# LSTM gate biases: from bf16 products on TensorE to scaled columns that ScalarE writes into the accumulation banks

## What was changed

For the pairs 2 to 15 of L1 and L3 ScalarE writes the bias into the bank, as a column for each gate, repeated over the pair's 128 columns, in two halves of 256 columns. The columns come with the small inputs and VectorE scales them once. TensorE's bias products stay for pairs 0 and 1 of both LSTMs and for the tanh recurrence, and so does the split of `gate_bias` on GpSimd. The loops of ScalarE, VectorE and TensorE are written from another point of the turn, and some neighbours in them change places.

```diff
@@ -44,7 +44,7 @@
     EARLY = 8
     LAST_TURN = 6
     TOP = 14
-    LAST_X3 = 0
+    LAST_X3 = 3
 
     ctx = ExitStack()
     with ctx:
@@ -59,10 +59,11 @@
         qT = sb("qT", [D, B * S])
         kT = sb("kT", [D, B * S])
         v_tok = sb("v_tok", [P, NG, D])
-        small = sb("small", [P, 2 * B + 6])
+        small = sb("small", [P, 2 * B + 6 + NW])
         condT = small[:, 0:B]
         condT_jg = small[:, B:2 * B]
         BQ1, BK1, BQ2, BK2, ALPHA, BV = (small[:, 2 * B + i:2 * B + i + 1] for i in range(6))
+        bias_columns = small[:, 2 * B + 6:2 * B + 6 + NW]
         wqk = sb("wqk", [D, 2, D])
         wv = sb("wv", [D, 4, D])
         ones = sb("ones", [P, P])
@@ -88,6 +89,7 @@
         upf = sb("upf", [P, 1], i32)
         gb_in = sb("gb_in", [96, 3, D])
         gb_rest = sb("gb_rest", [64, 3, D])
+        bias_scaled = sb("bias_scaled", [D, NW])
         gate_bias = sb("gate_bias", [96, 3, D], bf16)
 
         class Lstm:
@@ -107,6 +109,7 @@
                 self.igfc_r, self.c_r = sem(f"ig_fc{n}_ready"), sem(f"c{n}_ready")
                 self.hhi_r, self.h_r, self.hlo_r = sem(f"hhi{n}_ready"), sem(f"h{n}_ready"), sem(f"hlo{n}_ready")
                 self.sum_r = sem(f"x_after{n}_ready")
+                self.bias_r, self.o_r = sem(f"bias{n}_in_psum"), sem(f"o{n}_ready")
 
         bank = [ctx.enter_context(nc.psum_tensor(f"bank{i}", [P, 512], f32)) for i in range(8)]
         L1, L3 = Lstm(1, W1, 0, 0, 7), Lstm(3, W3, 1, 2, 6)
@@ -145,7 +148,7 @@
         scale_chain, up_ready, scale_ready = sem("scale_chain"), sem("up_ready"), sem("scale_ready")
         wxs_ready, whi_ready, wlo_ready = sem("WXs_ready"), sem("WHhi_ready"), sem("WHlo_ready")
         gb_chain, state_zero = sem("gate_bias_chain"), sem("cell_state_zeroed")
-        last_sum = sem("last_residual_sum")
+        last_sum, bias_ready = sem("last_residual_sum"), sem("bias_columns_scaled")
         pre2, h2hi_r, h2_r, h2lo_r, sum2_r = (sem("preact2_ready"), sem("hhi2_ready"), sem("h2_ready"),
                                               sem("hlo2_ready"), sem("x_after2_ready"))
 
@@ -255,10 +258,10 @@
                                         ALU.add).then_inc(L3.sum_r, 1)
 
             for k in range(NP + 1):
+                if 0 <= k - 2 < NP - 1:
+                    sum3(k - 2)
                 if k < NP:
                     sum1(k)
-                if 0 <= k - 1 < NP - 1:
-                    sum3(k - 1)
 
             pool.wait_ge(L3.h_r, S - 1)
             nc.gpsimd.tensor_tensor(x_run[:, S - 2, :], x_run[:, S - 2, :], L3.h[:, (S - 2) % 4, :],
@@ -361,7 +364,23 @@
                 if not 0 <= t < S:
                     return
                 bk, s = L.banks[(t // 2) % 2], t % 2
-                nc.scalar.activation(L.gates[:, 2:3, :], pair_cols(bk, 2, 3, s), ACT.Sigmoid, scale=unscale)
+                nc.scalar.activation(L.gates[:, 2:3, :], pair_cols(bk, 2, 3, s), ACT.Sigmoid,
+                                     scale=unscale).then_inc(L.o_r, 1)
+
+            def bias(L, p, half):
+
+                if not 2 <= p < NP:
+                    return
+                if p == 2 and half == 0:
+                    act.wait_ge(bias_ready, 1)
+                if half == 0:
+                    act.wait_ge(L.if_r, 2 * p - 2)
+                else:
+                    act.wait_ge(L.o_r, 2 * p - 2)
+                g0 = L.w0 + 2 * half
+                nc.scalar.activation(bank[L.banks[p % 2]][:, 2 * half * PB:(2 * half + 2) * PB].rearrange("p (g n) -> p g n", g=2),
+                                     bias_scaled[:, g0:g0 + 2].unsqueeze(2).to_broadcast([D, 2, PB]),
+                                     ACT.Copy).then_inc(L.bias_r, 1)
 
             def rnn_cols(t):
                 return bank[RNN_BANK + (t // 2) % 2][:, (t % 2) * B:(t % 2 + 1) * B]
@@ -385,28 +404,32 @@
                     return
                 nc.scalar.activation(h2hi[:, :], rnn_cols(t), ACT.Tanh, scale=unscale).then_inc(h2hi_r, 1)
 
-            for k in range(0, NP + 3):
+            for k in range(-2, NP + 2):
                 a = 2 * k
-                rnn_high(a - 3)
-                i_f(L1, a - 1)
-                g(L1, a - 1)
-                o(L1, a - 1)
-                tanh_c(L3, a - 5)
-                tanh_c(L1, a - 1)
-                i_f(L3, a - 4)
-                g(L3, a - 4)
-                o(L3, a - 4)
-                i_f(L1, a)
-                g(L1, a)
-                tanh_c(L3, a - 4)
-                rnn(a - 2)
-                rnn_high(a - 2)
-                o(L1, a)
                 tanh_c(L1, a)
+                bias(L3, k - 1, 1)
                 rnn(a - 1)
                 i_f(L3, a - 3)
                 g(L3, a - 3)
                 o(L3, a - 3)
+                rnn_high(a - 1)
+                i_f(L1, a + 1)
+                g(L1, a + 1)
+                o(L1, a + 1)
+                tanh_c(L3, a - 3)
+                bias(L3, k, 0)
+                bias(L1, k + 2, 0)
+                tanh_c(L1, a + 1)
+                bias(L1, k + 2, 1)
+                i_f(L3, a - 2)
+                g(L3, a - 2)
+                o(L3, a - 2)
+                i_f(L1, a + 2)
+                g(L1, a + 2)
+                tanh_c(L3, a - 2)
+                rnn(a)
+                rnn_high(a)
+                o(L1, a + 2)
 
 
         @block.vector
@@ -501,6 +524,12 @@
                 dve.wait_ge(up_ready, 1)
                 nc.vector.tensor_scalar(condTs[:, :], condT, upf[:, 0:1].bitcast(f32), None,
                                         ALU.mult).then_inc(cond_ready, 1)
+
+            def scaled_bias_columns():
+                dve.wait_ge(ld_small, 16)
+                dve.wait_ge(up_ready, 1)
+                nc.vector.tensor_scalar(bias_scaled[:, :], bias_columns, upf[:, 0:1].bitcast(f32), None,
+                                        ALU.mult).then_inc(bias_ready, 1)
 
             def weights_low(n):
                 lo, hi = W_PARTS[n]
@@ -597,6 +626,7 @@
             less_first(2)
             reciprocal(3)
             scaled_condition()
+            scaled_bias_columns()
             over_sum(3)
             transposed_close(2)
             less_first(3)
@@ -657,8 +687,18 @@
                 dve.wait_ge(L.h_r, t + 1)
                 nc.vector.tensor_tensor(L.hlo[:, :], L.h[:, t % 4, :], L.hhi[:, :], ALU.subtract).then_inc(L.hlo_r, 1)
 
-            for k in range(-1, NP + 2):
+            for k in range(0, NP + 3):
                 a = 2 * k
+                hidden_low(L3, a - 5)
+                hidden_high(L1, a - 1)
+                hidden(L1, a - 1)
+                hidden_low(L1, a - 1)
+                if k == 1:
+                    residual(2, slice(EARLY, S), x1_ready)
+                cell_terms(L3, a - 4)
+                cell(L3, a - 4)
+                cell_terms(L1, a)
+                hidden_high(L3, a - 4)
                 cell(L1, a)
                 hidden(L3, a - 4)
                 rnn_split(a - 2)
@@ -670,8 +710,8 @@
                     weights_low(1)
                 if k == 1:
                     residual(3, slice(EARLY, S), x1_ready)
+                sum2(a - 1)
                 sum2(a - 2)
-                sum2(a - 1)
                 cell_terms(L3, a - 3)
                 cell(L3, a - 3)
                 rnn_split(a - 1)
@@ -679,16 +719,6 @@
                 hidden_high(L3, a - 3)
                 cell(L1, a + 1)
                 hidden(L3, a - 3)
-                hidden_low(L3, a - 3)
-                hidden_high(L1, a + 1)
-                hidden(L1, a + 1)
-                hidden_low(L1, a + 1)
-                if k == 0:
-                    residual(2, slice(EARLY, S), x1_ready)
-                cell_terms(L3, a - 2)
-                cell(L3, a - 2)
-                cell_terms(L1, a + 2)
-                hidden_high(L3, a - 2)
 
             dve.wait_ge(L3.h_r, S)
             nc.vector.tensor_tensor(x_run[:, S - 1, :], x_run[:, S - 1, :], L3.h[:, (S - 1) % 4, :],
@@ -863,12 +893,12 @@
                     return
                 low_product(rnn_columns(t), W2, h2lo, h2lo_r, t, (0,)).then_inc(pre2, 1)
 
-            def next_bias(L, p, half):
-
-                if 0 < p < NP:
-                    if L is L3 and p == 1:
-                        pe.wait_ge(x1_ready, NC)
-                    bias_half(L, p, half)
+            def second_bias(L):
+
+                if L is L3:
+                    pe.wait_ge(x1_ready, NC)
+                bias_half(L, 1, 0)
+                bias_half(L, 1, 1)
 
             def next_rnn_bias(p):
                 if 0 < p < NP:
@@ -878,6 +908,8 @@
 
             def x_products(L, p, gates):
 
+                if 2 <= p < NP:
+                    pe.wait_ge(L.bias_r, 2 * p - 2)
                 if L is L1 and 0 < p < NP:
                     gates_from_x(L, p, gates)
                 if L is L3 and 0 <= p < NP:
@@ -925,15 +957,25 @@
             pe.wait_ge(x1_ready, 2)
             pe.wait_ge(x1_first, NC - 2)
```

(36 more changed lines are left out.)

## The computation

```python
x = x + L0(cond_1024, x)          # attention, difference of two softmaxes
x = x + L1(x, cond_1024, Wx, Wh, b)   # LSTM
x = x + L2(x, cond_1024, Wx, Wh, b)   # h = tanh(h @ Wh + x @ Wx + b)
x = x + L3(x, cond_1024, Wx, Wh, b)   # LSTM
# an LSTM step:
a = x_t @ Wx + b + h @ Wh             # (64, 4 * 128)
i, f, o = sigmoid(a[:, :128]), sigmoid(a[:, 128:256]), sigmoid(a[:, 256:384])
g = tanh(a[:, 384:])
c = f * c + i * g
h = o * tanh(c)
```

## The kernel as it stood

| | |
|---|---|
| time before, median of 3 runs | 113.59 us (113.27 to 113.89) |
| the profiled execution's own time | 113.3 us |
| its span | 111.5 us |
| busy: PE, VectorE, ScalarE, GpSimd | 91%, 77%, 62%, 28% |
| busy from 38 to 100 us: PE, VectorE, ScalarE | 60.05, 55.51, 42.70 of 62 us |
| chain that ended last: VectorE, PE, ScalarE, issue | 55%, 29%, 8%, 5% |
| bias products of the LSTMs, line 786 | 64, mean 274 ns |
| granted clock over the span | 0.994 |

### One profiled run, no edit

One profiled execution on the slowest core, in us unless ns is written; L12 is line 12 of the kernel. 1 busy time (PEld: TensorE's weight loads), 2 busy tenths in 40 slices (PEclk: granted clock), 3 DMA queues, 4 the chain that ended last, 5 costly groups with the idle time before them and its releaser, 6 DMA issues.

```text
span 111.5 us, 3970 instructions
## 1 busy us (share of the span) xinstructions
PE 101.4 (91%) x1466; PEld 86.1 (77%) x1466; DVE 86.0 (77%) x440; ACT 68.8 (62%) x347; POOL 31.5 (28%) x65
## 2 busy tenths in 40 slices
PE   6999989997989999999999999999999999896850
PEld 2556649996868898988989898898988989684620
DVE  0007997986888898989889898988989889895451
ACT  4174786973356686765768666686765768674420
POOL 7889468500101203031230303203031230303110
PEclk9999999999999999999999999999999999999997
DMA  2889100000000001010001000010010000000000
GB/s 65 250 253 389 67 0 0 0 3 6 0 3 9 0 24 28 1 29 3 24 0 32 24 6 24 0 32 21 3 29 1 24 9 26 24 6 24 0 24 24
DMA packets 4019, 4.13 MB, mean 37 GB/s; under 512 B 448, under 2 KB 3232, under 8 KB 4000
## 3 DMA queue, kind: packets, MB, share of 16 engines
q1 hardware_dynamic: 3712, 3.76, 10.8%
q10 hardware_dynamic: 288, 0.13, 0.4%
HBM read 2.84 MB, written 1.05 MB: 35 GB/s over the span
## 4 chain that ended last, share of the span: by engine, by line
DVE 55%; PE 29%; ACT 8%; issue 5%; DVEq 0%
DVE ig_fc L619 14%; DVE bank L625 12%; DVE hlo L658 6%; PE bank L807 5%; DVE h L639 5%; DVE hhi L631 5%; ACT gates L348 4%; PE bank L792 4%; DVE x_run L651 4%; PE bank L892 3%; PE bank L754 3%; DVE h2lo L645 3%; PE bank L731 3%; PE bank L801 2%; ACT bank L357 2%
## 5 line engine op out<-in xcount | busy, mean ns | idle before, releaser
L792 PE MATMUL bank<-x_run,WXs 128*128 128x128 f32 x256 | 38.2, 285 | 0.6 <-DVE x_run L651 0.6
L792 PEld LDWEIGHTS bank<-x_run,WXs 128*128 128x128 f32 x256 | 32.3, 192 | 1.4 <-DVE x_run L651 1.0
L348 ACT ACTIVATE gates<-bank 128x128 f32<-128x128 f32 x64 | 17.8, 278 | 13.3 <-PE bank L807 11.9
L619 DVE TENSOR_TENSOR ig_fc<-gates,bank 128x128 f32<-128x128 f32 x64 | 18.3, 286 | 8.0 <-ACT bank L357 7.4
L801 PE MATMUL bank<-hhi,WHhi 128*128 128x64 f16 x248 | 23.0, 193 | 1.1 <-DVE hhi L631 1.1
L254 POOL TENSOR_TENSOR x_run<-x_run,h 128x128 f32<-128x128 f32 x15 | 7.4, 491 | 56.3 <-DVE h L639 56.3
L801 PE MATMUL bank<-hhi,WHlo 128*128 128x64 f16 x248 | 22.7, 193 | 0.0
L373 ACT ACTIVATE bank<-bank 128x64 f32<-128x64 f32 x64 | 13.3, 208 | 11.8 <-DVE bank L625 9.6
L801 PEld LDWEIGHTS bank<-hhi,WHhi 128*128 128x128 f16 x248 | 17.6, 97 | 2.9 <-DVE hhi L631 2.1
L807 PE MATMUL bank<-hlo,WHhi 128*128 128x64 f16 x248 | 17.8, 194 | 1.7
L801 PEld LDWEIGHTS bank<-hhi,WHlo 128*128 128x128 f16 x248 | 16.9, 98 | 0.4
(11 more groups left out here) (100 smaller groups left out, 161.6 us busy)
## 6 DMA issues: line engine op xcount, KB each, us to landing
out<-x_run SPq DMA_DIRECT2D x16, 64.0 KB, 1.6
xT<-xT_in SPq DMA_DIRECT2D x3, 256.0 KB, 6.1
WH<-wh_in SPq DMA_DIRECT2D x1, 576.0 KB, 7.2
WX<-wx_in SPq DMA_DIRECT2D x1, 576.0 KB, 8.2
xT<-xT_in SPq DMA_DIRECT2D x2, 128.0 KB, 3.2
wv<-wv_in SPq DMA_DIRECT2D x1, 256.0 KB, 4.9
gb_in<-gate_bias_in SPq DMA_DIRECT2D x1, 144.0 KB, 3.9
wqk<-wqk_in ACTq DMA_DIRECT2D x2, 64.0 KB, 3.4
```

The source lines that it names most:

```text
L348: nc.scalar.activation(L.gates[:, 0:2, :], pair_cols(L.banks[(t // 2) % 2], 0, 2, t % 2), ACT.Sigmoid, scale=unscale).then_inc(L.if_r, 1)
L619: nc.vector.tensor_tensor(L.igfc[:, :, :], L.gates[:, 0:2, :], L.g_and_c, ALU.mult).then_inc(L.igfc_r, 1)
L792: last = mm(bank[L.banks[p % 2]][:, g * PB:(g + 1) * PB], WXs[:, L.w0 + g, :], x_of(p), start=False, stop=False, skip_group_check=True)
```

## Expected

It took a chain mostly on VectorE, through TensorE and ScalarE, to set the steady turn, unchanged at 4.8 us. The start's gain and some TensorE slack made 113.59 less about 0.4, given as 113.1 us; range 111.9 to 114.5 us.

## Measured

New time over old: 1.0043, so close to no change.

| | before | after |
|---|---|---|
| time, median of 20 runs each | 113.79 us (113.27 to 114.3) | 114.31 us (113.38 to 116.17) |
| ratio, 95% interval | | 1.0043 (1.0024 to 1.0062) |
| profiled execution, its span | 113.3 us, 111.5 us | 113.38 us, 111.6 us |
| TensorE products | 1466 | 1410 |
| 56 to 100 us, busy: PE, VectorE, ScalarE | 42.53, 39.48, 30.31 us | 42.62, 40.09, 40.00 us |

The kernel became slower by 0.43%, which is 0.49 us of 113.79, with an interval of 0.27 to 0.71 us. Two slow executions, after's 116.17 us in this table and one of before at 157.16 us further down, are left out of all that follows, and a third, of after at 115.02 us in the last run, is left out of its ratio but stands in its counts. The two profiled executions differ by only 0.08 us, so they hold just a part of the measured difference.

The account below looks back on a forecast made before the run.

Parts of the forecast that it names:

- The bias products lie beside the chain in the steady turns: Steady turns: TensorE's four bias products of 0.11 us a turn fill waiting time; removing them leaves the turn at 4.8 us.
- ScalarE's writes fit into its waits: Each turn: four 256-column writes, 0.29 us each, go into ScalarE waits of 0.52, 0.43 and 0.38 us.
- The overrun in front of the tanh of L1's cell: Two writes, 0.58 us, overrun their gap by roughly 0.05 us; L1's reordered low product gives about that back.
- The other moves in the loops: Remaining reordering in the engines' loops: only a rotation of the loop, so the turn stays at 4.8 us.
- The gain at the start: Start, where the chain runs over TensorE: two to four bias products of 0.11 us go, gaining 0.2 to 0.4 us.
- The further slack on TensorE: Some slack won on TensorE, given no size of its own, beside the start's gain in the total of about 0.4 us.
- VectorE's small operation: Before the recurrences: one more small operation on VectorE, costing at most 0.2 us.

Follow-up runs that it names:

- the last run: The whole change measured once more, unaltered, on a third chip beside the kernel before at 113.58 us: 114.12 us, ratio 1.0036.

## Review

### Why the prediction was wrong

The forecast was 113.1 us with faster as the likeliest side. The kernel takes 114.31, inside the range and on the other side of before by more than the measurement's uncertainty.

**The bias products lie beside the chain in the steady turns, so that taking them away shortens nothing there: right, as far as tried.** A turn takes 4.79 us against 4.78, and without the products and without the writes in their place the stretch from the first product of gates and cell to the last sum of such products takes 82.62 us against 82.64. Before's order of the loops was not tried without the products. TensorE is busy for 91% of the span, more than any other engine, and that share told nothing of what its products were worth. The Trainium skill, Perfetto Trace Analysis, section Identifying the Most-Contended Engine, says that the matmul's busy share is no good measure of how near TensorE is to its limit. This trace agrees: 56 products fewer left it at 101.3 us busy of 101.4.

**ScalarE's writes fit into its waits: right.** A write was put at 0.29 us (0.18 and twice 0.05 make 0.28); two take 0.61. The overrun in front of the tanh of L1's cell was put at 0.05 us; it is 0.09, and the chain does not see it. ScalarE went from 30.31 to 40.00 us busy of 44 for nothing lost: with the writes and their wait left out the stretch is 82.62 us, with all 56 it is 82.58.

**The other moves in the loops, a rotation that costs nothing: wrong for the order by itself.** With the new order and all bias products still on TensorE, the 61st product of gates and cell comes 75.79 us after the first, against 75.56 in before. Without the products the same order takes 75.50 to 75.54 us. So the 0.06 us that the whole change wins is a net figure: 0.23 us lost by the order, 0.29 us won back as the products go. That kernel took 114.06 us against 113.88, a difference within its uncertainty.

**The gain at the start, 0.2 to 0.4 us: the step that failed.** The bias products were read off the chain of before and taken to shorten the kernel by their own length. From the first to the last gates only 0.06 us came back (82.64 to 82.58). Behind those products stood the next limit: L2's products with x wait for GpSimd's sum, and that sum for VectorE's hidden state. Counted from the first gates, the first two of these products start after 4.18 and 8.71 us in both kernels, though two bias products ahead of the second are gone. A piece of a chain is worth only the distance to the chain next to it. The further slack on TensorE that filled the sum up to 0.4 us had no row at all, and 113.59 less 0.4 is 113.19 and not 113.1.

**VectorE's small operation, at most 0.2 us: too small.** With the scaling of the bias columns on VectorE the time from the scale factor to the first gates is 7.83 us, and in before 7.59. The six traces with one such operation in this place have 7.83 to 7.86 us. Three traces have 7.58: two of kernels without it, and one where it stands behind the low parts of the weights. Five of it in the old place give 8.31. It holds VectorE for 0.14 us and the operation behind it grows from 0.28 to 0.40.

**TensorE's clock near the end: not in the prediction.** In part of the executions of every kernel but one the mean granted clock is under 0.987. In the four of these that were profiled it falls to half, 1.2 GHz, for 3.4 us after about 104 us. In the trace of the whole change with such a fall TensorE had been busy for 1.89 of the 3 us from 100 to 103; before had 2.01, at full clock. Such an execution takes 0.89 us more in the recurrences, as the six products that are to keep the clock up take 2.55 instead of 1.46 us and stand in the chain with 2.36 of them. The Trainium skill, TensorE: Matmul & The Clock Gate, Part 1, says that the clock is set by how busy the engine has been of late. The runs bear on it: with four more products that compute nothing placed there, TensorE was busy for 2.32 and 2.83 us in two stretches of 3 us instead of 1.89 and 2.40, and the fall came in 0 of 12 executions, against 5 of 12 of the whole change and 7 of 12 without bias products on the same chip.

**The main cause of the outcome** is that the gain is not there, while a cost is. In matched rows the change gives back 0.06 us and loses 0.24 us to the scaling operation on VectorE: 0.18 us slower where the clock is the same. This is shown. The measured 0.49 us is more, and the rest is only in part explained.

Part of the rest may be the clock. Over all its runs 23 of 43 executions of the whole change had the fall, and 23 of 80 of before, whose first 20 have no clock on record. With medians 0.4 us apart in before and 0.6 to 0.9 us in the change, that makes an estimate of 0.53 * 0.75 - 0.29 * 0.4 = 0.28 us, and with the 0.18 about the measured size. I do not call that sum shown, for two reasons. Where both ran on one chip, the two kernels without bias products of pairs 2 to 15 on TensorE had the fall as often as before (9 of 24 against 13 of 34). And with the fall gone by four more products the kernel was still at 1.0040 of before.

Another part may be the start. At a mean clock of 0.987 to 0.998 before's median is 113.48 us (33 of 80 executions), at 0.999 and 1.000 it is 113.78 us (24). The whole change in its first measurement had 4 of 19 of the first kind, at 113.65 us, and 7 of the second, at 114.24. Three traces of the second kind reach the scale factor at 18.50 to 18.70 us, four of the first at 18.11 to 18.33. On the chip where they ran side by side, 15 of before's 29 executions were of the first kind, 5 of 12 of the whole change, 4 of 12 with the four more products, and none of 12 with the products taken away, no writes and no scaling. This last kernel was at 1.0040 of before by its median, but its five executions without the fall, at 113.75 us, are level with before's 113.72 of the same kind. Why the kinds are so unequally frequent is open. The small load, wider by nine columns in every kernel but before, was not tried alone.

### What to carry to other kernels

Before counting a piece of the chain as gain, look for what would end the same wait next, and how far off it is. A preparation step that an off-path saving needs is not free because it is small: put it where its engine waits (here VectorE's 1.17 us before the first gates), and read the rows behind it too. Where dummy products keep the clock up, look at an execution in which it fell: there they may be what is waited for.

### What the runs showed of the hardware

- One and the same program had TensorE at full clock from 103 to 109 us in one execution and at 0.80 and 0.63 of it in another, with TensorE's waits no longer than 0.62 us from 100 to 104 us. The two executions first profiled differ by 0.08 us, the medians by 0.52: one profiled execution can miss most of what a change does.
- A 128x9 scaling on VectorE took 0.22 us in its row and held the engine for 0.14 us, against 0.25 and 0.16 for a 128x64 one beside it. Behind a single one the next operation took 0.40 instead of 0.28 us, behind five it took 0.28. Why was not tried.
- Among executions without that fall, a mean granted clock of 0.992 to 0.995 went with a short start (scale factor at 18.11 to 18.33 us, four traces) and a clock that fell only after TensorE's last product; a mean of 1.000 went with 18.50 to 18.70 us (three traces).
- ScalarE's write of a repeated column into a bank, 128x256, took 0.38 us in its row and 0.30 us of the engine's time when two stood in a row.
